# Expert matrix w1: read in place at a register's address, without the copy for each tile

**Profile.** The page is one execution under the profiler, slowest core; times in us unless marked ns, Lnnn a source line. Parts: engine busy times, 40 slices in busy tenths (PEclk is TensorE's granted clock), DMA queues, the critical chain, the costliest instruction groups (busy, mean ns, idle before and its releaser), DMA issues. The chain is left out here.

```text
span 480.9 us, 14759 instructions
## 1 busy us (share of the span) xinstructions
PE 412.5 (86%) x4980; PEld 335.5 (70%) x4981; DVE 378.6 (79%) x886; ACT 257.5 (54%) x636; POOL 307.5 (64%) x407
## 2 busy tenths in 40 slices
PE   5878899798997998798799787417899999999993
PEld 2557776676876866676777665215899999999992
DVE  3568979998998999999999997452777777777771
ACT  2678787695895887597598675110222222222220
POOL 4579787898998998798799898534133333333211
PEclk9799999998998999899899998755999999999998
DMA  7242333344344335235234332105776666664420
GB/s 249 76 135 85 122 100 119 79 136 103 103 127 121 97 109 163 68 97 159 70 101 143 79 84 68 58 22 171 267 254 223 240 223 221 229 236 190 191 104 0
DMA packets 35850, 65.16 MB, mean 135 GB/s; under 512 B 6032, under 2 KB 21718, under 8 KB 35809
## 3 DMA queue, kind: packets, MB, share of 16 engines
q1 hardware_dynamic: 32128, 58.19, 36.6%
q0 software_dynamic: 3488, 6.36, 4.6%
q10 hardware_dynamic: 192, 0.08, 0.1%
HBM read 31.73 MB, written 7.33 MB: 81 GB/s over the span
## 5 line engine op out<-in xcount | busy, mean ns | idle before, releaser
L1185 PE MATMUL ps_u<-lnTh,awh 128*128 128x128 f16 x384 | 73.8, 233 | 21.3 <-DVE lnTl L797 19.0
L1185 PE MATMUL ps_u<-lnTl,awh 128*128 128x128 f16 x384 | 73.5, 232 | 0.0
L1185 PE MATMUL ps_u<-lnTh,awl 128*128 128x128 f16 x384 | 73.3, 232 | 0.0
L492 ACT ACTIVATE probs<-ps_s,small 128x256 f32<-128x256 f32 x128 | 60.3, 484 | 21.6 <-DVE small L832 21.0
L614 ACT ACTIVATE vh<-k_cos 128x512 f16<-128x512 f32 x23 | 14.5, 629 | 87.4 <-DVE k_cos L1118 87.4
L1185 PEld LDWEIGHTS ps_u<-lnTh,awh 128*128 128x128 f16 x384 | 40.2, 105 | 28.7 <-DVE lnTl L797 17.0
L1424 PE MATMUL ps_u<-w2h,vh 128*128 x184 | 50.4, 274 | 0.0
L1424 PE MATMUL ps_u<-w2h,vl 128*128 x184 | 50.1, 273 | 0.0
L1424 PE MATMUL ps_u<-w2l,vh 128*128 x184 | 50.1, 273 | 0.0
L832 DVE TENSOR_REDUCE small<-ps_s 128x2 f32<-128x512 f32 x64 | 43.6, 680 | 5.3 <-PE ps_s L1220 5.3
L797 DVE SCALAR_TENSOR_TENSOR pTl<-ps_t,pTh 128x512 f16<-128x512 f32 x64 | 43.3, 677 | 0.0
(11 more groups left out here) (187 smaller groups left out, 1473.9 us busy)
## 6 DMA issues: line engine op xcount, KB each, us to landing
stage<-in_L_ffn_w_dram SPq DMA_DIRECT2D x32, 512.0 KB, 3.9
kT<-w1h SPq DMA_DIRECT2D x12, 512.0 KB, 3.1
kT<-w1l SPq DMA_DIRECT2D x12, 512.0 KB, 3.8
awh<-w1h SPq DMA_DIRECT2D x11, 512.0 KB, 3.0
awl<-w1l SPq DMA_DIRECT2D x11, 512.0 KB, 3.7
rec_dram<-rec SPq DMA_DIRECT2D x16, 258.0 KB, 3.2
awl<-awh SPq DMA_DIRECT2D x64, 64.0 KB, 2.0
xc<-in_ctx_dram SPq DMA_DIRECT2D x16, 128.0 KB, 2.2
```

The lines of the kernel that those rows point to most:

```text
L492: ins = act.activation(probs[j % 2][:, i, :], ps_s[:, i, 0:2 * P], ACT.Exp, bias=nmax[j % 2][:, i:i + 1], accum_out=rsum[st.par(AT)][:, h: ...
L1185: ins = pe.matmul(out, lhs[k][a], rhs[k][b], start=(c == 0), stop=(c == n - 1))
```

**Old kernel.**

| | before |
|---|---|
| time, median of 3 runs | 487.59 us (482.13 to 489.81) |
| span of the profiled execution | 480.9 us |
| PE busy | 412.5 us (86%) |
| DVE busy | 378.6 us (79%) |
| ACT busy | 257.5 us (54%) |
| POOL busy | 307.5 us (64%) |
| hardware DMA queue q1 | 58.19 MB, 36.6% of 16 engines' span |

**Reference program.**

```python
x = x + _L0_xattn_ref(ctx_1024, _layernorm(x, axis=-1), ...)      # 16 batches x 128 tokens, D = 256
x = x + _L0_ffn_ref(_layernorm(x, axis=-1), ...)
...
# in _L0_ffn_ref: E = 8 experts, D = 256, F = 1024
eid = jnp.argmax(aff, axis=-1)
xln = xn * ln_g[eid] + ln_b[eid]
for e in range(E):
    h = jax.nn.relu(xln @ w1[e] + b1[e])
    ffn = ffn + onehot[:, e:e + 1] * (h @ w2[e] + b2[e])
out = x + alpha * ffn
```

**Modification.**

`hidden` reads the tile's expert number into a register and takes its stationary operands straight from w1h and w1l at that register's address, as `project_out` does with its moving operands. The copies, their buffers, their semaphore and TensorE's wait on it are gone; SyncE has nothing left to do in the second stage but to wait for the end.

```diff
-        w1c = [[kT_all[:, 0:2, :].rearrange("p a n -> p (a n)"), kT_all[:, 2:4, :].rearrange("p a n -> p (a n)")],
-               [aw[0][:, 0:W1], aw[1][:, 0:W1]]]
...
             sp.wait_ge(tiles_ready, 1)
 
-            def copy_w1(t, par, free):
-                e = sp.value_load(tile_e[0:1, bass.ds(t, 1)], min_val=0, max_val=E - 1)
-                if free is not None:
-                    wait_alone(sp, hid_ps, free)
-                for i, w in enumerate((w1h, w1l)):
-                    sp.dma_start(w1c[par][i], w[:, bass.ds(e, 1), :].rearrange("p a n -> p (a n)"))\
-                        .then_inc(w1c_in[par], 16)
-
-            for t in range(3):
-                if t == 1:
-                    sp.wait_ge(g_in[0], 16)
-                copy_w1(t, t % 2, 2 * (t - 1) if t >= 2 else None)
-            with sp.Fori(0, (TILES - 3) // 2) as it:
-                for t in (3, 4):
-                    copy_w1(it * 2 + t, t % 2, it * 4 + 2 * (t - 1))
...
-            def hidden(n, n_w1, par):
-                pe.wait_ge(w1c_in[par], n_w1)
+            def hidden(t, n, par):
+                e = expert(t)
                 pe.wait_ge(xgT_split, n)
                 for f in range(FB):
                     ins = split_mm(ps_h[par][f // 4][:, (f % 4) * P:(f % 4 + 1) * P],
-                                   [[w[:, k * FF + f * P:k * FF + (f + 1) * P] for w in w1c[par]] for k in range(KD)],
+                                   [[w[:, e, k * FF + f * P:k * FF + (f + 1) * P] for w in (w1h, w1l)]
+                                    for k in range(KD)],
                                    [[xgT[a][:, k, :] for a in range(2)] for k in range(KD)])
...
-                    hidden(r * 4 + (t + 1), r * 64 + 32 * (t // 2 + 1), t % 2)
+                    hidden(r * 4 + t, r * 4 + (t + 1), t % 2)
```

More of the change, by code:

```diff
@@ L290, in xattn_moe_kernel @@
         buffers_clear = sem("buffers_clear")
-        w1c_in = [sem(f"w1c_in{i}") for i in range(2)]
         g_in = [sem(f"g_in{i}") for i in range(4)]
```

**Predicted.** The second stage was taken as bound by TensorE, its queue becoming the limit: a tile at 8.0 us against 5.83, 2.2 x 23 = 50 us, less 1 us, on 487.6 gives about 536 us, 8 in 10 between 514 and 556.

**Effect.** The edit cost 9.3% of the run time.

| | before | after |
|---|---|---|
| time, median | 484.86 us (481.43 to 489.81, 4 runs) | 530.02 us (527.36 to 531.55, 4 runs) |
| ratio | | 1.093, 95% interval 1.087 to 1.099 |
| span of the profiled execution | 480.9 us | 529.8 us |
| PE busy | 412.5 us (86%) | 443.9 us (84%) |
| hardware DMA queue q1 | 58.19 MB | 34.07 MB |

The kernel became slower by 9.3%, about 45 us. In the kernel after, the helper's line is L1167, `expert` L1377, the transposes L1384, and `project_out` L1404 and L1407.

What follows compares the result with a forecast made beforehand.

Steps and rivals of the forecast that it cites:

- The way to the other side: In hidden, w1 offsets become instruction constants, one register serves a tile; time stays near 487 us; within 2% given 0.07.
- The sum for a tile: TensorE's in-order queue in the second stage: hidden, its load, project_out with its load, transposes, waits and loop, 8.0 us against 5.83.
- `hidden` was put at 3.9 us: In hidden, 16 groups with two new addresses each take 0.24 us on TensorE's queue: 3.9 us instead of 2.7.
- its count of tiles: Second stage: 23 tiles, each 2.2 us longer, add 50 us before 1 us is subtracted at the start.
- 1 us taken off at the start: Start of the second stage: without a copy beside it, the first gather might land earlier, worth 1 us at most.
- The load of the expert number: In hidden, its own load from first register instruction to first address adds about 0.8 us a tile to TensorE's queue.
- The clock: Second stage: if TensorE's granted clock falls in the new gaps, the change costs more; no size given.

**Why the prediction was right, and where its terms were off.**

- **The cause.** The change made the kernel slower, 530.0 us against 484.9, because TensorE's instruction queue, and not its array, came to set the pace of the second stage. For each tile the queue now computes 32 addresses of w1 (two for each group of three matmuls) with register instructions and loads the expert number a second time. In the trace after, such a group starts every 0.24 us, while the array needs 0.17 us for its three matmuls; a tile went from 5.83 to 7.88 us (the mean of 21 tiles). With the weight loads still at a register's address, but only two addresses computed for a tile, the kernel took 488.25 us, 1.002 of before (0.997 to 1.007; before took 487.9 us on that chip). That shows it: the address instructions are the cause, and neither the weight load at a register's address nor the place from which the weights are read. The way to the other side that the forecast named, that the offsets within w1 would go into the instructions as constants and one register would serve a whole tile, did not come about: the trace has a register instruction for each of the 32 addresses.
- **The sum for a tile.** It was forecast at 8.0 us, from what `project_out`, which already read w2 at a register's address, had cost the queue. Measured from the first `project_out` to the last but one (350.58 to 515.98 us, 21 tiles) it is 7.88 us. `hidden` was put at 3.9 us and took 3.8. The forecast of 536 us was 6 us too high: 3 us of that is the time of before that it started from, 487.6 against 484.9 with a run more. The rest is its count of tiles, 23 at 2.2 us each, with 1 us taken off at the start (49 us). In the traces 21 tiles grew by 2.05 us each (43.0 us), the time from the first `hidden` to the first `project_out` grew by 2.6 us (7.8 to 10.4), and the last stretch, which holds no `hidden`, did not grow (2.94 and 2.92 us). That is 45.7 us, where the medians moved by 45.
- **The load of the expert number.** It was entered as 0.8 us for a tile. With one of the two loads taken away the time was 516.1 us in one run, and a tile took 7.01 us on average instead of 7.88: 0.87 us. The forecast set this time at `hidden`, whose load it is. In the trace it stands ahead of `project_out`, as 15.8 us of idle time put down to "issue". The slow matmuls of `project_out` let the queue work ahead: its last address starts at 423.2 us and its last matmul at 424.1. The load of `hidden` fits into that lead (423.6 to 424.2), and `hidden` then leaves no lead for the load that follows (428.2, with the first matmul of `project_out` at 429.31). The place differs, the sum does not.
- **The price is a limit, not a sum.** With two addresses instead of 32 both loads were still there and the time was that of before. With 16 addresses (half of the matrix still copied) it was 495.6 us in one run beside 487.9 for before, and a tile took 6.19 us: half of the addresses cost 8 us, about a sixth of the loss. The queue's sum for that tile had been estimated at 6.1 us ahead of the run. As long as the queue's work for a tile stays under the array's 5.83 us, it costs next to nothing.
- **The copies.** Their removal was forecast to give at most 1 us, and 1 us was entered. With w1 read at fixed addresses and no copy, the kernel took 1.002 of before (0.997 to 1.007): the DMA share of the stretch fell from 0.60 to 0.16, and the time did not follow by more than that interval, about 2.4 us either way. The 1 us was to come from a first gather of tokens that lands earlier. It did not: the gather took 3.40 us from issue to landing before the change and 3.46 us after it, and TensorE stood idle for it 1.24 and 1.28 us. That term measured nothing.
- **The clock.** The prediction left open that the new gaps might lower TensorE's granted clock, at a further cost. From 372 to 512 us it stayed at 1.00, gaps and all. Between 343 and 372 us it was 0.94, where before it was 1.00: from 348 to 350 us it was 0.50, the lower level of 1.2 GHz. The 48 matmuls of one `hidden` started over 4.6 us there (345.87 to 350.43) instead of 3.8, so this is about 1 us of the 45. TensorE had stood idle for 1.5 us just ahead of it, but before the change it had stood idle for 1.6 us at the same place without a fall, so no run shows what lowered the clock.

The trace shows a register instruction for 46 or 32 ns, which is 78 ns for the pair of a group; the pair and its three matmuls nevertheless take 0.24 us of the queue. With half of the matrix copied a group had the instruction of 46 ns alone, and sixteen groups went through the queue in 1.9 us, 0.13 us each. So the second instruction, shown for 32 ns, costs the queue about 0.11 us, an estimate from these two paces. The Trainium skill ("Perfetto Trace Analysis", Per-engine timelines) says of an instruction that the sequencer alone works off that only its execution is shown in the profile, without its fetch, decode and semaphore work. These traces agree, with 0.11 us beside 32 ns: the price of such an instruction is read from one start to the next, and not from its duration. What the rest of that time is made of, no run shows.

**What to carry to other kernels.**

When an operand of TensorE moves to a register's address, count the different addresses for each group of matmuls, price them by start to start on the engine's queue, and add the register loads; then compare the queue's sum for a tile with the array's. Here two addresses beside three matmuls of 256 columns (0.33 us) were hidden, and two beside three matmuls of 128 columns (0.17 us) set the pace. A copy into a fixed buffer that nobody waits for was a cheap way to keep them off the queue: 1 MB a tile, at a DMA share of 0.60, cost no time that could be measured.

**What was not expected of the hardware.**

Cutting the DMA share of the stage from 0.60 to 0.16 moved nothing: the matmuls kept their pace (366 and 367 in 28 us), so the copies of 512 KB within SBUF did not slow the weight loads beside them. And the queue runs only a short way ahead of the array: in the kernel before, where `hidden` had no register instruction to hold the queue up, the load for `project_out` started at 402.1 us, about 1 us ahead of the first matmul that follows it (403.15). After the change the gap of up to 0.9 us opens in nearly every tile (21 of 23), as soon as `hidden` is issued at the queue's own pace, though `project_out` had given the queue time to spare just before.
